# Two attention blocks of a fused six-part network: queries and keys turned by halves of the heads, and the windowed scores made for two heads at a time

**Profile.** How to read it: one execution, slowest core, us unless ns; L and a number is a source line. 1 busy time by engine, 2 the same in 40 slices (tenths; PEclk the granted TensorE clock), 3 DMA queues, 4 the chain that set the end, 5 groups by cost and what they waited for, 6 DMA issues and landing times.

```text
span 104.8 us, 1943 instructions; the slowest of 8 cores (102.9 to 104.8 us)
## 1 busy us (share of the span) xinstructions
PE 95.3 (91%) x690; PEld 79.7 (76%) x690; DVE 70.0 (67%) x181; ACT 59.3 (57%) x130; POOL 39.6 (38%) x78
## 2 busy tenths in 40 slices
PE   5899998699989999999999999899569999999990
PEld 4478887599467669899999987488459987779850
DVE  4355747699175975799999994369875535336751
ACT  5124105998727623589999999483586461315600
POOL 6800028799202002059997777053000047110000
PEclk9999999999999999999999999999999999999999
DMA  2899999960000000000000000000000000000001
GB/s 60 154 297 269 325 306 288 346 237 0 0 0 6 0 0 0 0 3 0 0 0 6 0 0 0 0 0 6 0 0 3 0 0 6 0 0 0 0 0 50
DMA packets 1531, 6.19 MB, mean 59 GB/s; under 512 B 305, under 2 KB 882, under 8 KB 1266
## 3 DMA queue, kind: packets, MB, share of 16 engines
q1 hardware_dynamic: 1378, 5.95, 19.1%
q10 hardware_dynamic: 144, 0.13, 0.4%
HBM read 5.95 MB, written 0.13 MB: 58 GB/s over the span
## 4 chain that ended last, share of the span: by engine, by line
PE 75%; DVE 12%; ACT 5%; issue 3%; DMA 3%; ACTq 0%; DVEq 0%
PE bank L649 14%; PE bank L384 7%; PE bank L642 7%; PE bank L644 3%; PE bank L493 3%; PE bank L700 3%; PE bank L539 3%; DMA xs<-in_x 3%; PE bank L519 2%; PE bank L474 2%; PE bank L415 2%; PE bank L742 2%; PE bank L503 2%; PE bank L580 1%; DVE Kp L972 1%
## 5 line engine op out<-in xcount | busy, mean ns | idle before, releaser
L384 PE MATMUL bank<-drive_in 128*128 128x256 bf16 x150 | 21.4, 288 | 1.1 <-DVE drive_in L906 1.1
L358 POOL TENSOR_TENSOR h_s<-ET 128x256 f32<-128x256 f32 x25 | 17.6, 735 | 7.8 <-ACT ET L869 6.6
L1078 DVE TENSOR_TENSOR z_s<-bank,PB 128x1024 f32<-128x1024 f32 (+1 forms) x17 | 18.8, 1152 | 0.0
L384 PEld LDWEIGHTS bank<-drive_in 128*128 128x128 bf16 x150 | 15.5, 105 | 4.0 <-DVE drive_in L906 1.1
L869 ACT ACTIVATE ET<-z_s,l2w 128x512 f32<-128x512 f32 x26 | 16.7, 709 | 1.6 <-DVE z_s L1078 1.6
L649 PE MATMUL bank<-h_s,W 128*128 128x256 f32 x64 | 17.5, 384 | 0.0
L642 PE MATMUL bank<-XN_C,W_hi 128*128 128x256 f32 x32 | 12.6, 395 | 0.0
L976 DVE TENSOR_REDUCE negmax<-bank 128x2 fp32r<-128x512 f32 (+1 forms) x16 | 8.9, 588 | 4.2 <-PE bank L470 3.4
L649 PEld LDWEIGHTS bank<-h_s,W 128*128 128x128 f32 x64 | 10.5, 189 | 1.6 <-POOL h_s L358 0.7
L811 ACT ACTIVATE ET<-bank 128x512 f32<-128x512 f32 (+1 forms) x16 | 7.8, 518 | 4.0 <-PE bank L509 3.4
L642 PE MATMUL bank<-XN_C,W_lo 128*128 128x256 f32 x32 | 9.0, 281 | 0.0
(11 more groups left out here) (269 smaller groups left out, 203.2 us busy)
## 6 DMA issues: line engine op xcount, KB each, us to landing
W<-in_W SPq DMA_DIRECT2D x2, 2048.0 KB, 14.7
exw<-in_exw SPq DMA_DIRECT2D x1, 836.0 KB, 18.9
l3w<-in_l3w SPq DMA_DIRECT2D x1, 304.0 KB, 4.9
l1w<-in_l1w SPq DMA_DIRECT2D x1, 256.5 KB, 4.7
xs<-in_x ACTq DMA_DIRECT2D x1, 128.0 KB, 2.8
out<-XN_T SPq DMA_DIRECT2D x1, 128.0 KB, 1.7
wd<-in_wd SPq DMA_DIRECT2D x1, 64.5 KB, 3.0
wbc<-in_wbc SPq DMA_DIRECT2D x1, 64.0 KB, 2.5
```

The source lines that it names most:

```text
L358: nc.gpsimd.tensor_tensor(h_s[:, f % H_RING, :], g_s[:, f % G_RING, 0, :], g_s[:, f % G_RING, 1, :], ALU.add).then_inc(s_hp, 1)
L384: nc.tensor.matmul(bank[b][:, 0:N], drive_in[:, 0:P], drive_in[:, :], start=True, stop=True)
L1078: nc.vector.tensor_tensor(z_s[:, pair % Z_RING, tiles, :, :], up[:, tiles, :, :].broadcast_to(shape), PB[:, None, :, :].broadcast_to(shape ...
```

**Timings so far.**

| | before |
|---|---|
| median of 3 runs | 106.37 us (106.01 to 106.53) |
| the profiled execution | 106.51 us, span of its slowest core 104.8 us (cores 102.9 to 104.8) |
| granted TensorE clock | 0.994 to 1.0 of full speed on all cores |
| busy share, slowest core | PE 91%, PEld 76%, DVE 67%, ACT 57%, POOL 38% |
| chain that ended last | PE 75%, DVE 12%, ACT 5%, issue 3%, DMA 3% |
| first attention block of 8 heads | transposes from 17.35 us, scores from 20.57 us |
| last attention block | transposes from 75.18 us, scores from 78.39 us |

**Task.**

```python
def _L1_conv_ref(x, W_qkv, b_qkv, W_proj, b_proj):
    NUM_HEADS = 8
    ...
    qkv = jnp.einsum('bchw,oc->bohw', x, W_qkv) + b_qkv[None, :, None, None]
    qkv = qkv.reshape(B, 3, heads, head_dim, N)
    ...
    attn = jnp.einsum('bhnd,bhdm->bhnm', q, k) * scale
    attn = jax.nn.softmax(attn, axis=-1)
    out = jnp.einsum('bhnm,bhmd->bhnd', attn, v)
    ...
    out = jnp.einsum('bchw,oc->bohw', out, W_proj) + b_proj[None, :, None, None]

def _L3_attn_ref(h, rope_cos, rope_sin, W_q, W_k, W_v, W_o, q_norm_w, k_norm_w):
    B, T, D, H, C, WIN = (2, 512, 128, 8, 16, 32)
    ...
    q = _rms_norm(q, q_norm_w)
    k = _rms_norm(k, k_norm_w)
    ...
    q = _apply_rope(q.transpose(0, 2, 1, 3), cos_p, sin_p).transpose(0, 2, 1, 3)
    k = _apply_rope(k.transpose(0, 2, 1, 3), cos_p, sin_p).transpose(0, 2, 1, 3)
    ...
    sw_mask = (j <= i) & (j > i - WIN)
    logits = jnp.einsum('bthc,bshc->bhts', q, k) / np.sqrt(C).astype(np.float32)
    logits = jnp.where(sw_mask[None, None], logits, jnp.float32(-jnp.inf))
    attn = jax.nn.softmax(logits, axis=-1)
    out = jnp.einsum('bhts,bshc->bthc', attn, v).reshape(Bx, Tx, H * C)
    return out @ W_o
...
x = _L0_conv_ref(x, ...)
x = x + _L1_conv_ref(_gn(x), ...)
t = _to_tokens(x)
t = t + _L2_attn_ref(_ln_t(t))
t = t + _L2_ffn_ref(_ln_t(t), ...)
t = t + _L3_attn_ref(_ln_t(t), ...)
t = t + _L3_ffn_ref(_ln_t(t), ...)
```

**Modification.**

- In both blocks the transposes are ordered by halves of the heads: heads 0 to 3 of both tiles first. A bank now holds both tiles of four heads. TensorE waits only for the three copies of heads 0 to 3 before the first scores, and for the rest before head 4.
- VectorE copies the queries and the odd keys of heads 0 to 3. ScalarE copies the even keys, and then everything of heads 4 to 7.
- In the last block the scores, their band and their maxima are made for two heads at a time, one product of each kind for a tile; the first tile has no keys of the window ahead of it, so its width is 128 instead of 160 columns a head. Two pairs of banks take turns.
- ScalarE's roundings move: those of `W1` from ahead of the exponentials in the first block to behind them, those of the last experts' weights from ahead of the exponentials to between them. GpSimd subtracts five chunks of `W1` instead of three, VectorE three instead of five.

```diff
@@ -42,6 +42,7 @@
 QK_BANKS, V_BANK, V3_BANK = {1: (1, 2), 3: (3, 4)}, 6, 7
 WC_BANK, R2_BANKS = 7, (0, 1)
 S_RING, T_RING = 3, 4
+PAIR_BANKS = ((0, 1), (2, 7))
 
 
 RSQRT_BITS, RSQRT_SCALE = 521616403.0, 0.82407290
@@ -124,7 +125,7 @@
 
         W1_hi, W1_lo = sb("W1_hi", [P, FT, P], F32R), sb("W1_lo", [P, FT, P], F32R)
         FPC = 4
-        W1_CHUNKS, W1_ON_POOL = FT // FPC, 3
+        W1_CHUNKS, W1_ON_POOL = FT // FPC, 5
         EX_CHUNKS = [slice(c, min(c + FPC * P, EX_IN)) for c in range(0, EX_IN, FPC * P)]
         Wg_hi, Wg_lo = sb("Wg_hi", [P, EXPERTS], F32R), sb("Wg_lo", [P, EXPERTS], F32R)
         ex_hi, ex_lo = sb("ex_hi", [P, EX_IN], F32R), sb("ex_lo", [P, EX_IN], F32R)
...
@@ -461,18 +467,28 @@
 
                         if u >= S_RING:
                             pe.wait_ge(s_nm[L], u - S_RING + 1)
+                        if u == HEADS // 2:
+                            pe.wait_ge(s_QKa[L], 4)
                         to = bank[u % S_RING]
-                        q, k = Qs[:, u // HPB, :], Kp[:, u, :]
-                        if windowed:
-                            nc.tensor.matmul(to[:, 0:2 * KEYS], identb[:, :], bandb[:, :, :].rearrange("p t s -> p (t s)"),
+                        for t in range(NT):
+                            ins = nc.tensor.matmul(to[:, t * N:(t + 1) * N], Qs[:, u // HPB, T(t)], Kp[:, u, :], start=True, stop=True)
+                        ins.then_inc(s_S[L], 1)
+
+                    def pair_scores(b):
+
+                        if b == 1:
+                            pe.wait_ge(s_v[L], NT)
+                        if b >= 2:
+                            pe.wait_ge(s_QKa[L], 4)
+                            pe.wait_ge(s_nm[L], NT * (b - 1))
+                        for t in range(NT):
+                            to, keys = bank[PAIR_BANKS[b % 2][t]], slice(WIN * (1 - t), KEYS)
+                            width = keys.stop - keys.start
+                            pair = to[:, 0:HPB * width].rearrange("p (h k) -> p h k", h=HPB)
+                            nc.tensor.matmul(pair, identb[:, :], bandb[:, t, None, keys].broadcast_to([P, HPB, width]),
                                              start=True, stop=False, skip_group_check=True)
-                            nc.tensor.matmul(to[:, WIN:KEYS], q[:, T(0)], k[:, T(0)], start=False, stop=False, skip_group_check=True)
-                            nc.tensor.matmul(to[:, KEYS:2 * KEYS], q[:, T(1)], k[:, P - WIN:N], start=False, stop=True,
-                                             skip_group_check=True).then_inc(s_S[L], 1)
-                        else:
-                            for t in range(NT):
-                                ins = nc.tensor.matmul(to[:, t * N:(t + 1) * N], q[:, T(t)], k, start=True, stop=True)
-                            ins.then_inc(s_S[L], 1)
+                            nc.tensor.matmul(pair, Qs[:, b, T(t)], Kp[:, HPB * b:HPB * (b + 1), (t + 1) * P - width:(t + 1) * P],
+                                             start=False, stop=True, skip_group_check=True).then_inc(s_S[L], 1)
 
                     def spans(kt):
 
@@ -484,6 +500,8 @@
 
                         if u >= T_RING:
                             pe.wait_ge(s_E[L], u - T_RING + 1)
+                        if u in (2, 3):
+                            pe.wait_ge(s_QKa[L], 2 * u - 2)
                         to = bank[S_RING + u % T_RING]
                         if windowed:
                             nc.tensor.matmul(to[:, 0:2 * KEYS], identb[:, :], bandTb[:, :, :].rearrange("p t s -> p (t s)"),
@@ -495,7 +513,7 @@
 
                     def shifted(u):
 
-                        pe.wait_ge(s_nm[L], u + 1)
+                        pe.wait_ge(s_nm[L], NT * (u // HPB + 1) if windowed else u + 1)
                         to = bank[S_RING + u % T_RING]
                         for t in range(NT):
                             of_tile = negmax[:, t, u:u + 1].broadcast_to([P, P])
@@ -529,17 +547,28 @@
 
                     free = 7 if L == 1 else 2
                     drive(f"l{L}_prep", free)
-                    for t in range(NT):
-                        for kind in range(2):
-                            if L == 1 and t == 1 and kind == 1:
-                                pe.wait_ge(s_v[L], 1)
-                            pe.wait_ge(s_hi[L], 2 * t + kind + 1)
-                            pe.wait_ge(s_lo[L], 2 * t + kind + 1)
-                            for b in range(BLOCKS):
-                                ins = nc.tensor.transpose(bank[3 + 2 * t + kind][:, T(b)],
-                                                          qk_T[:, t, kind, HPB * b:HPB * (b + 1), :, :].rearrange("p h r d -> p (h r d)"),
-                                                          ident[:, :])
-                            ins.then_inc(s_qkT[L], 1)
+
+                    def turn_qk(t, kind, pair):
+
+                        pe.wait_ge(s_lo[L], 2 * t + kind + 1)
+                        for b in range(2):
+                            ins = nc.tensor.transpose(bank[3 + 2 * pair + kind][:, b * N + t * P:b * N + (t + 1) * P],
+                                                      qk_T[:, t, kind, HPB * (2 * pair + b):HPB * (2 * pair + b + 1), :, :].rearrange("p h r d -> p (h r d)"),
+                                                      ident[:, :])
+                        return ins
+
+                    pe.wait_ge(s_hi[L], 2)
+                    turn_qk(0, 0, 0)
+                    turn_qk(0, 1, 0)
+                    turn_qk(0, 0, 1)
+                    pe.wait_ge(s_hi[L], 2 * NT)
+                    for kind in range(2):
+                        turn_qk(1, kind, 0).then_inc(s_qkT[L], 1)
+                    turn_qk(1, 0, 1).then_inc(s_qkT[L], 1)
+                    if L == 1:
+                        pe.wait_ge(s_v[L], 1)
+                    turn_qk(0, 1, 1)
+                    turn_qk(1, 1, 1).then_inc(s_qkT[L], 1)
                     drive(f"l{L}_after_qkt", free)
                     if L == 3:
                         pe.wait_ge(s_consts, 2)
@@ -549,18 +578,32 @@
                         pe.wait_ge(s_kzero, 3)
                     if L == 3:
                         pe.wait_ge(s_R[2], 1)
-                    pe.wait_ge(s_QKv[L], 3)
-                    pe.wait_ge(s_QKa[L], 3)
-                    for u in range(S_RING):
-                        scores(u)
-                    for u in range(S_RING):
-                        scoresT(u)
-                    for u in range(HEADS):
-                        shifted(u)
-                        if u + S_RING < HEADS:
-                            scores(u + S_RING)
-                            scoresT(u + S_RING)
-                    pe.wait_ge(s_v[L], 1 if L == 1 else NT)
+                    pe.wait_ge(s_QKv[L], 2)
+                    pe.wait_ge(s_QKa[L], 1)
+                    if windowed:
+                        for b in range(2):
+                            pair_scores(b)
+                        for u in range(HPB):
+                            scoresT(u)
+                        for b in range(BLOCKS):
+                            for u in range(HPB * b, HPB * (b + 1)):
+                                shifted(u)
+                            if b + 1 < BLOCKS:
+                                for u in range(HPB * (b + 1), HPB * (b + 2)):
+                                    scoresT(u)
+                            if b + 2 < BLOCKS:
+                                pair_scores(b + 2)
+                    else:
+                        for u in range(S_RING):
+                            scores(u)
+                        for u in range(S_RING):
+                            scoresT(u)
+                        for u in range(HEADS):
+                            shifted(u)
+                            if u + S_RING < HEADS:
+                                scores(u + S_RING)
+                                scoresT(u + S_RING)
+                        pe.wait_ge(s_v[L], 1)
                     values(0, bank[7])
                     values(1, bank[2])
                     turn_outputs(0, bank[3], s_ov0[L])
@@ -779,7 +822,11 @@
                     act.wait_ge(s_W1, 16)
                     nc.scalar.copy(W1_hi[:, FPC * c:FPC * (c + 1), :], W1[:, FPC * c:FPC * (c + 1), :]).then_inc(s_w1h, 1)
 
-                def attention(L, windowed, meanwhile):
+                def split_experts(c):
+                    act.wait_ge(s_exw, 32)
+                    nc.scalar.copy(ex_hi[:, EX_CHUNKS[c]], ex_in[:, EX_CHUNKS[c]]).then_inc(s_exh, 1)
+
+                def attention(L, windowed):
 
                     act.wait_ge(s_zero, 4)
                     for t in range(NT):
@@ -795,25 +842,37 @@
                             nc.scalar.copy(to.bitcast(F32R), x[:, kind, :, None, :].broadcast_to([P, HEADS, 2, HD])).then_inc(s_hi[L], 1)
                     if L == 1:
                         keep_v(L)
-                    for t, i in ((0, 0), (0, 1), (1, 0)):
```

(70 more changed lines are left out.)

**Forecast.** It took both attention blocks as serial around PE's wait for transposes and copies, and PE as gapless in the last block. 106.37 - 0.86 (earlier copy) - 0.2 (paired scores, net) = 105.3 us, range 104.7 to 106.2.

**Effect.** New time over old: 1.016, so slower.

The changed kernel takes 107.94 us (107.74 to 108.20, 4 runs) where the kernel before takes 106.19 us (105.68 to 106.53, 4 runs): a ratio of 1.016, with a 95% interval of 1.011 to 1.020. It is slower, by about 1.7 us, and lies outside the predicted range.

A forecast was written before the change was run, and what follows sets the result against it.

The forecast's parts named there:

- The first copy of the turned queries: Both attention blocks: the first Qs copy waits for eight transposes instead of twelve, 0.43 us saved twice, 0.86 us.
- Scores for two heads at a time: Last block: a pair streams 288 band columns a head instead of 320, half the weight loads; about 0.5 us over eight heads.
- some of it goes back: Last block: reducing both tiles before a pair's first shift and casts between exps give time back, leaving 0.2 us net.
- both tiles must be reduced before the first shift: Last block: each pair's first shift must follow both tiles' reductions, named as giving back gain; no separate size.
- ScalarE's moved roundings and later copies find idle time: ScalarE: the moved roundings and three later copies were taken to fit idle time; no cost counted.
- The way to the other side that I named: Both blocks: ScalarE's later copies and casts make PE wait for heads 4 to 7, about 0.7 us each; 106.9 us; slower 0.06.

**Why the prediction was wrong.**

The main cause of the measured outcome is GpSimd's work in the norm behind the first attention block. The kernel splits the weights W1 into a rounded part and a rest; the rest is a subtraction, made in eight chunks of 128x512. Before, GpSimd made three of them, all ahead of the norm's factor. The change gives GpSimd five, two ahead of the factor and three right behind it:

```diff
+                for c in range(2):
+                    rest_of_W1(c)
...
                 factor(0)
+                for c in range(2, W1_ON_POOL):
+                    rest_of_W1(c)
```

These three run for 3.71 us without a pause. VectorE's two norm products, SBUF to SBUF on 128x128, wait for them: 2.04 us instead of 0.60 us, and the first starts 0.39 us later. The next block's scores come 5.72 us after the attention's last product instead of 3.90 us, 1.82 us more. In this wait TensorE is idle for 0.82 us and 0.90 us, and on some cores its granted clock then falls from full speed (2.4 GHz) towards half (1.2 GHz), a mean of 0.60 over the next 3.5 us on the slowest core. That core loses another 1.26 us there, about 1.05 us by the clock and 0.20 us because VectorE's later work is late too, as on the cores that kept their clock. Together that is +3.08 us, and the two attention blocks give back 1.37 us: +1.71 us by the traces of the slowest cores, and 1.75 us between the medians (106.19 and 107.94 us). The two profiled executions themselves differ by 1.23 us only, mostly because the core read in the changed kernel reached the first of these stages 0.53 us earlier.

That it is this move is shown from both sides. With two of these subtractions put behind the factor in the kernel before, and nothing else, the kernel took 110.11 us instead of 106.64 us. With the changed attention blocks kept and no subtraction behind the factor, it took 105.74 us instead of 106.64 us, and no core's clock fell (a mean of 0.995 or more over the whole span in all four executions). With the subtractions left in place and TensorE's gap filled with 15 more products on zeros, the stall was the same, the clock stayed full, and the kernel took 107.22 us instead of 106.64 us: the clock is a consequence of the gap, worth 1.1 us, and not the whole loss.

How the stall works, as far as the traces show it: each of VectorE's products ends just behind the end of a GpSimd subtraction, one product to one subtraction. The changed kernel's second norm product:

```profile
33.95 1.30 DVE L1065 TENSOR_SCALAR XN_T<-R,mv,rstd 128x128 f32<-128x128 f32 x1
```

It ended at 35.25 us, and the second subtraction, which began at 33.90 us and takes 1.27 us, at 35.17 us. The product takes 0.34 us undisturbed (both in 0.60 us in the kernel before). The first one ended at 34.02 us, 0.08 us behind the first subtraction. The Trainium skill, "SBUF — State Buffer", section "Who interferes with whom", says that VectorE and GpSimd share a pair of SBUF ports, that whichever takes it holds it for the whole instruction and the other is blocked, and that `tensor_scalar` is among the operations that can take both of VectorE's ports when its operands allow it. The traces agree with that rule: these products, SBUF to SBUF, waited, while VectorE's statistics on PSUM (`bn_stats`) kept their 0.52 us inside a GpSimd subtraction (31.90 us, in the kernel with none behind the factor, where GpSimd's went on to 32.80 us). The port itself is named by the page; the runs show that the subtractions are what is waited for.

Point by point:

- The first copy of the turned queries needs eight transposes instead of twelve, 0.43 us in each block: right. First transpose to first scores fell from 3.22 to 2.78 us and from 3.21 to 2.79 us.
- Scores for two heads at a time give about 0.5 us in the last block, some of it goes back, 0.2 us net: the direction was right, the size was off. From the first scores to the second product with the values it is 7.58 us instead of 8.12 us, 0.54 us net. A pair takes 1.61 us instead of 1.83 us, 0.22 us less where the estimate was 0.14 us; from the first scores to the first product with the values, all pairs together, it is 6.62 us instead of 7.34 us, 0.72 us less. What goes back is 0.18 us: TensorE waits 0.26 us for the last exp, which stands behind the small cast, where it waited 0.08 us. That both tiles must be reduced before the first shift cost TensorE no wait, because it had the transposed scores to make in between.
- ScalarE's moved roundings and later copies find idle time: right for ScalarE, and this is the step that failed by what it left out. The roundings moved, and so did the subtractions that wait for them. I asked whether ScalarE was free at the new places, and counted nothing for GpSimd, which the change moved into the one stretch where VectorE's work from SBUF to SBUF is all that TensorE waits for. It cost 1.82 us as a wait and 1.26 us behind it. The kernel before shows the contrast: GpSimd had been idle for 6.21 us ahead of its factor and did nothing in the norm behind it, and VectorE's two products took 0.60 us.
- The way to the other side that I named, TensorE waiting for ScalarE's copies of heads 4 to 7, 0.7 us in each block, did not happen: both blocks became shorter. The kernel became slower in a way that I had not named.

Without the moved subtractions the kernel becomes faster, as forecast: the gains of the two blocks alone give 106.19 - 0.43 - 0.94 = 104.8 us, and the kernel that had the changed blocks and nothing behind the factor took 0.9 us less than the one before, with 0.37 us of the difference lost in the last norm, for a reason that stays open.

**What to carry to other kernels.**

When work moves between engines, follow every engine that it touches, and ask of each new place what else runs there: an idle engine is not free when its neighbour's critical instruction shares something with it. A GpSimd stream of SBUF work belongs where VectorE reads PSUM or waits itself (here ahead of the factor, beside the attention block), not behind the instruction that releases VectorE. And a wait of TensorE can cost twice, as here, once as itself (1.82 us) and once by the clock behind it (about 1.1 us); filling the gap took back the second part only.

**What the runs showed of the hardware that was not expected.**

- Two waits of TensorE of 0.8 to 0.9 us each, with products on zeros ahead of and behind them, were enough for the clock to fall on two of eight cores (3 and 6) in the changed kernel's profiled execution and on four of eight (0, 2, 5 and 6) in the kernel before with two subtractions put behind the factor. All eight cores had the same two waits, to 0.01 us, and which of them fell changed from one execution to the next (two to five of the changed kernel's cores, four to six of the other's, by their mean clock of 0.977 to 0.984). The slowest core sets the time, so the kernel pays where a core falls that is late already: core 3 did (106.0 us), while core 6, 1.6 us ahead of it in the norm, fell too and ended at 104.3 us.
- A VectorE subtraction with both inputs in SBUF also met GpSimd's: in the kernel with nothing behind the factor, one chunk of W1 took VectorE 0.83 us beside GpSimd's second and third chunk, which together took 2.95 us instead of twice 1.27 us; four such VectorE chunks took 2.49 us with GpSimd idle, 0.62 us each.
- In three of the experiments (the kernel before with two subtractions behind the factor, the changed kernel with none behind it, and the latter with two VectorE instructions fewer) the last norm's first product on VectorE started about 0.37 us late on all eight cores (1.25 or 1.26 us instead of 0.89 us after VectorE's last work), in the chain as issue behind a factor that was ready. In the kernel before, the changed kernel and the one with the gap filled it did not. The number of VectorE instructions doesn't explain it (179, 179 and 177 in the three with the delay, 181, 177 and 177 in the three without). Its cause is open.
